# A feature basis of one operation each, and a product on 32x32 tiles, in a polynomial attention

### What is the reference?

```python
q = clip(q * 0.25, -1, 1); k = clip(k * 0.25, -1, 1)
tq = cheb_features(q, 11) * beta          # T_0 = 1, T_1 = x, T_m = 2 x T_(m-1) - T_(m-2)
tk = cheb_features(k, 11)
kv  = einsum("bhskm,bhsv->bhkmv", tk, v)  # sums over the tokens
out = einsum("bhsdm,bhdmv->bhsv", tq, kv) # the product
return out @ w_out.T
```

### Which lines change?

The features become other polynomials, each made by one operation: the squares (orders 2, 4, 8, 6, 10) on ScalarE with scale and bias inside, the products (orders 3, 5, 7, 9) on VectorE as (a - 0.5) * b. A fixed matrix `t` writes each Chebyshev polynomial as a combination of the new ones. It is applied to the small sums: a table of products of its entries, weighted with beta on GpSimd and added up on VectorE into `mix`, multiplies the turned sums, even and odd orders apart, with a reduction over the orders. The sums of both batches are turned out of PSUM as soon as the last is there, ahead of the mix of the first batch; the mix of the second batch and the last clip come behind the features of chunk 6. The mixed matrices stay 32 columns wide, and the product is issued as four matmuls of 32 rows by 32 columns for each 512 tokens and order: row group g writes column group g for the first 512 tokens and g + 1 for the second, into another bank. The output of the second 512 tokens thus comes out turned by 32 partitions, and a second copy of w_out with its rows turned alike is loaded for it.

```diff
+EVENS, ODDS = (0, 2, 4, 6, 8, 10), (1, 3, 5, 7, 9)
+MIX = len(EVENS) ** 2 + len(ODDS) ** 2
+SQUARES = (2, 4, 8, 6, 10)
+PRODUCTS = (3, 5, 7, 9)
+USE_ORDER = (0, 1, 2, 3, 4, 5, 8, 7, 6, 9, 10)
...
-                                   w[:, k, :], start=(k == 0), stop=(k == KD - 1))
+                                   w(i)[:, k, :], start=(k == 0), stop=(k == KD - 1))
...
-            project_and_add(nc, pe, mem, aT, w_out, lambda i: None, projected)
+            project_and_add(nc, pe, mem, aT, (lambda i: w_out) if layer == 0 else (lambda i: w_out[:, i % QT // 4]),
+                            lambda i: None, projected)
...
-    kv = a.take(2 * B * M * P).rearrange("p (o b m c) -> p o b m c", o=2, b=B, m=M)
-    turned_kv = a.take(M * 32).rearrange("p (m c) -> p m c", m=M)
+    kv = a.take(2 * B * M * 32).rearrange("p (o b m c) -> p o b m c", o=2, b=B, m=M)
+    turned_kv = a.take(4 * M * 32).rearrange("p (n m c) -> p n m c", n=4, m=M)
+    mixed_kv = a.take(M * 32).rearrange("p (m c) -> p m c", m=M)
+    table = a.take(MIX * M)
+    weighted = a.take(2 * MIX * M).rearrange("p (o x m) -> p o x m", o=2, x=MIX)
+    mix = a.take(2 * MIX).rearrange("p (o x) -> p o x", o=2)
+    terms = a.take(len(EVENS) ** 2 * 32)
     w_in = a.take(KD * 3 * D).rearrange("p (k n) -> p k n", k=KD)
-    mem.w_out = a.take(KD * D).rearrange("p (k n) -> p k n", k=KD)
+    mem.w_out = a.take(2 * KD * D).rearrange("p (h k n) -> p h k n", h=2, k=KD)
...
+            for o in range(2):
+                nc.gpsimd.tensor_tensor(weighted[:, o, :, :], table.rearrange("p (x m) -> p x m", x=MIX),
+                                        mem.beta[:, o, None, :].broadcast_to([P, MIX, M]),
+                                        ALU.mult).then_inc(table_weighted, 1)
...
-            def even(c, m):
-                n = 5 * c + m // 2
+            def square(c, m):
                 if m == 2:
                     act.wait_ge(clipped, pieces(c))
                 elif m in (4, 8):
-                    act.wait_ge(even_ready, 5 * c + m // 4)
+                    act.wait_ge(even_ready, squares(c, m // 2))
                 else:
-                    act.wait_ge(odd_ready, 4 * c + m // 4)
-                nc.scalar.activation(order(c, m), order(c, m // 2), ACT.Square).then_inc(squared, 1)
-                act.wait_ge(squared, n)
-                nc.scalar.activation(order(c, m), order(c, m), ACT.Identity, scale=2.0,
-                                     bias=mem.const[:, K_MINUS:K_MINUS + 1]).then_inc(even_ready, 1)
+                    act.wait_ge(odd_ready, products(c, m // 2))
+                half = order(c, m // 2)
+                if m in (4, 8):
+                    ins = nc.scalar.activation(order(c, m), half, ACT.Square, scale=2.0,
+                                               bias=mem.const[:, K_MINUS:K_MINUS + 1])
+                else:
+                    ins = nc.scalar.activation(order(c, m), half, ACT.Square, scale=1.0 if m == 2 else 4.0)
+                ins.then_inc(even_ready, 1)
...
-                for m in (6, 8, 10):
-                    even(c, m)
+                for m in (8, 6, 10):
+                    square(c, m)
...
-            def odd(c, m):
-                n = 4 * c + m // 2
-                lo = m // 2
+            def product(c, m):
+                even, other = {3: (2, 1), 5: (4, 1), 7: (4, 3), 9: (8, 1)}[m]
                 if m == 3:
                     dve.wait_ge(clipped, pieces(c))
-                if m in (3, 7):
-                    dve.wait_ge(even_ready, 5 * c + (m + 1) // 4)
-                if m > 3:
-                    dve.wait_ge(odd_ready, 4 * c + (m + 1) // 4 if m < 9 else 4 * c + 2)
-                nc.vector.tensor_tensor(order(c, m), order(c, lo), order(c, lo + 1), ALU.mult).then_inc(product, 1)
-                dve.wait_ge(product, n)
-                nc.vector.scalar_tensor_tensor(order(c, m), order(c, m), 2.0, order(c, 1), ALU.mult,
-                                               ALU.subtract).then_inc(odd_ready, 1)
+                if m == 7:
+                    dve.wait_ge(odd_ready, products(c, 3))
+                else:
+                    dve.wait_ge(even_ready, squares(c, even))
+                nc.vector.scalar_tensor_tensor(order(c, m), order(c, even), -0.5, order(c, other), ALU.add,
+                                               ALU.mult).then_inc(odd_ready, 1)
+            def turn_sums(b):
+                dve.wait_ge(used, 2 * b + 2)
+                for o in range(2):
+                    nc.vector.transpose(turned_kv[:, 2 * b + o, :, :].rearrange("p m c -> p (m c)"),
+                                        mem.ps[:, SUMS + 2 * b + o, 0:M * 32]).then_inc(sums_turned, 1)
             def assemble(b):
-                dve.wait_ge(used, 2 * b + 2)
-                block = mem.const[:, K_BLOCK:K_BLOCK + P]
+                block = mem.const[:, K_BLOCK:K_BLOCK + 32]
+                dve.wait_ge(sums_turned, 2 * b + 2)
                 for o in range(2):
-                    link(nc.vector.transpose(turned_kv.rearrange("p m c -> p (m c)"),
-                                             mem.ps[:, SUMS + 2 * b + o, 0:M * 32]))
-                    link(nc.vector.tensor_tensor(turned_kv, turned_kv,
-                                                 mem.beta[:, o, :, None].broadcast_to([P, M, 32]), ALU.mult))
-                    nc.vector.tensor_tensor(
-                        kv[:, o, b, :, :].rearrange("p m (g c) -> p m g c", g=G32),
-                        turned_kv[:, :, None, :].broadcast_to([P, M, G32, 32]),
-                        block.rearrange("p (g c) -> p g c", g=G32)[:, None, :, :].broadcast_to([P, M, G32, 32]),
-                        ALU.mult).then_inc(kv_ready, 1)
+                    for first, n, x0 in ((0, len(EVENS), 0), (1, len(ODDS), len(EVENS) ** 2)):
+                        t = terms[:, 0:n * 32 * n].rearrange("p (y c x) -> p y c x", y=n, c=32)
+                        g = mix[:, o, x0:x0 + n * n].rearrange("p (y x) -> p y x", y=n)
+                        own = turned_kv[:, 2 * b + o, first:M:2, :].rearrange("p x c -> p c x")
+                        link(nc.vector.tensor_tensor(t, g[:, :, None, :].broadcast_to([P, n, 32, n]),
+                                                     own[:, None, :, :].broadcast_to([P, n, 32, n]), ALU.mult))
+                        link(nc.vector.tensor_reduce(mixed_kv[:, first:M:2, :], t, AX.X, ALU.add))
+                    nc.vector.tensor_tensor(kv[:, o, b, :, :], mixed_kv, block[:, None, :].broadcast_to([P, M, 32]),
+                                            ALU.mult).then_inc(kv_ready, 1)
                     dve.wait_ge(kv_ready, 2 * b + o + 1)
             clip(0)
             for c in range(8):
-                odd(c, 3)
-                odd(c, 5)
+                product(c, 3)
+                product(c, 5)
                 if c == 0:
                     clip(1)
-                odd(c, 7)
-                if 1 <= c < 7:
+                product(c, 7)
+                if 1 <= c < 6:
                     clip(c + 1)
-                odd(c, 9)
-                if c in (2, 4):
-                    assemble(c // 2 - 1)
+                product(c, 9)
+                if c == 1:
+                    dve.wait_ge(table_weighted, 2)
+                    for o in range(2):
+                        link(nc.vector.tensor_reduce(mix[:, o, :], weighted[:, o, :, :], AX.X, ALU.add))
+                if c == 4:
+                    turn_sums(0)
+                    turn_sums(1)
+                    assemble(0)
+                if c == 6:
+                    assemble(1)
+                    clip(7)
...
+                pe.wait_ge(kv_ready, 2 * b + o + 1)
                 if c < 6:
-                    pe.wait_ge(kv_ready, 2 * o + 2)
+                    pe.wait_ge(sums_turned, 2 * o + 2)
                 else:
-                    pe.wait_ge(kv_ready, 2 * b + o + 1)
                     pe.wait_ge(o_kept, 2 * (c - 6) + 2)
-                for m in range(M):
+                for m in USE_ORDER:
                     if m == 1:
                         pe.wait_ge(clipped, pieces(c))
-                    elif m and m % 2 == 0:
-                        pe.wait_ge(even_ready, 5 * c + m // 2)
+                    elif m in SQUARES:
+                        pe.wait_ge(even_ready, squares(c, m))
                     elif m:
-                        pe.wait_ge(odd_ready, 4 * c + m // 2)
+                        pe.wait_ge(odd_ready, products(c, m))
                     for h in range(2):
-                        ins = nc.tensor.matmul(mem.ps[:, 2 * o + h, :], kv[:, o, b, m, :],
-                                               order(c, m)[:, h * N:(h + 1) * N], start=(m == 0), stop=(m == M - 1))
+                        for g in range(G32):
+                            rows, j = slice(32 * g, 32 * g + 32), (g + h) % G32
+                            ins = nc.tensor.matmul(mem.ps[32 * j:32 * j + 32, 2 * o + h, :], kv[rows, o, b, m, :],
```

(58 more changed lines are left out.)

### What does the profiler show before the change?

The page is one execution under the profiler, slowest core; times in us unless marked ns, Lnnn a source line. Parts: engine busy times, 40 slices in busy tenths (PEclk is TensorE's granted clock), DMA queues, the critical chain, the costliest instruction groups (busy, mean ns, idle before and its releaser), DMA issues. The chain is left out here.

```text
span 1502.0 us, 18445 instructions
## 1 busy us (share of the span) xinstructions
PE 1289.3 (86%) x5444; PEld 637.4 (42%) x5445; DVE 736.0 (49%) x1345; ACT 577.4 (38%) x1076; POOL 259.3 (17%) x256
## 2 busy tenths in 40 slices
PE   0768999998999997699946879943999999999996
PEld 0431233232323253455523334521666666666664
DVE  6538777877887236256648796273111111111111
ACT  0330667676767742033313875010222222222221
POOL 7001100000000003713342000003222222222211
PEclk9985999999999998899977999966999999999998
DMA  3282830333030040222240000025111122111661
GB/s 101 73 201 105 192 44 3 44 44 45 3 43 2 1 152 15 105 71 81 83 154 9 1 0 1 22 90 191 19 29 22 22 60 74 22 23 27 227 232 14
DMA packets 53330, 99.40 MB, mean 66 GB/s; under 512 B 7918, under 2 KB 37806, under 8 KB 50960
## 3 DMA queue, kind: packets, MB, share of 16 engines
q1 hardware_dynamic: 41600, 77.24, 18.2%
q0 software_dynamic: 11664, 21.32, 6.2%
HBM read 68.26 MB, written 31.20 MB: 66 GB/s over the span
## 5 line engine op out<-in xcount | busy, mean ns | idle before, releaser
L534 DVE TENSOR_REDUCE NM<-banks 128x1 f32<-128x1024 f32 x256 | 301.2, 1218 | 83.1 <-PE banks L579 83.0
L512 ACT ACTIVATE arena<-banks 128x512 f32<-128x512 f32 x512 | 269.1, 601 | 113.1 <-PE banks L612 113.0
L1441 PE MATMUL banks<-arena 128*128 x624 | 276.1, 595 | 0.0
L1381 DVE TENSOR_TENSOR arena<-arena,banks 128x1024 f32<-128x1024 f32 x39 | 47.6, 1221 | 323.1 <-ACT arena L1329 323.1
L579 PE MATMUL banks<-arena 96*128 96x512 bf16 x512 | 173.1, 414 | 16.3 <-PEq L214 13.1
L1465 PE MATMUL banks<-arena 128*128 x780 | 182.3, 381 | 2.1 <-DVE arena L1396 0.8
L1441 PEld LDWEIGHTS banks<-arena 128*128 128x128 f32 x624 | 116.2, 191 | 131.9 <-issue 131.9
L612 PE MATMUL banks<-arena 99*128 99x512 bf16 x512 | 153.4, 386 | 11.1 <-DVE NM L534 9.2
L1465 PEld LDWEIGHTS banks<-arena 128*128 128x128 f32 x780 | 145.0, 190 | 39.3 <-issue 23.2
L621 PE MATMUL banks<-arena 128*32 128x512 f32 x1024 | 147.9, 612 | 0.0
L1329 ACT ACTIVATE arena<-banks 128x512 f32<-128x512 f32 x78 | 42.3, 595 | 245.2 <-PE banks L1441 245.2
(11 more groups left out here) (206 smaller groups left out, 1308.6 us busy)
## 6 DMA issues: line engine op xcount, KB each, us to landing
arena<-in_gu SPq DMA_DIRECT2D x8, 2048.0 KB, 8.5
arena<-qk_parts SPq DMA_DIRECT2D x96, 128.0 KB, 6.3
arena<-in_dn SPq DMA_DIRECT2D x8, 1024.0 KB, 11.0
qk_parts<-arena SPq DMA_DIRECT2D x16, 384.0 KB, 2.5
rows<-const SPq DMA_DIRECT2D x1, 5304.0 KB, 23.4
arena<-rows SPq DMA_DIRECT2D x39, 136.0 KB, 2.1
arena<-in_w SPq DMA_DIRECT2D x1, 4608.0 KB, 14.2
arena<-parts SPq DMA_DIRECT2D x8, 512.0 KB, 7.7
```

The costliest lines, as they stand in the source:

```text
L512: nc.scalar.activation(mem.e[:, u % 4, j * N:(j + 1) * N], mem.ps[:, pair_of(unit_mod(s, qb, u)).start + j, :], ACT.Exp).then_inc(exp_done, 1)
L534: nc.vector.tensor_reduce(mem.NM[:, qb, mb:mb + 1], mem.ps[:, pair, :], AX.XY, ALU.max, negate=True).then_inc(ms_free, 1)
L1441: ins = nc.tensor.matmul(mem.ps[:, GU[0] + q, :], xgT[:, p, k, :], w[:, k, q * N:(q + 1) * N], start=(k == 0), stop=(k == KD - 1))
```

### How fast was the old version?

| | |
|---|---|
| time, median of 3 | 1500.29 us (1499.65 to 1503.06) |
| profiled execution: its time, its span | 1503.8 us, 1502.0 us |
| TensorE matmuls busy (PE) | 1289.3 us, 86% |
| VectorE busy (DVE) | 736.0 us, 49% |
| ScalarE busy (ACT) | 577.4 us, 38% |
| GpSimd busy (POOL) | 259.3 us, 17% |

### What was expected?

In the polynomial attention it took TensorE to wait for VectorE's features in the sum phase and to be the bound itself in the product phase. Terms -14, -30, +10 and +3 sum to -31: 1469 us, range 1450 to 1495.

### Faster or slower?

New time over old: 0.9748, so faster.

| | before | changed |
|---|---|---|
| time, median | 1499.97 us (1499.01 to 1503.06, 4 runs) | 1462.37 us (1461.00 to 1465.01, 4 runs) |
| profiled execution: time, span | 1503.8 us, 1502.0 us | 1461.0 us, 1459.2 us |
| TensorE matmuls busy (PE) | 1289.3 us | 1247.3 us |
| VectorE busy (DVE) | 736.0 us | 717.8 us |
| ScalarE busy (ACT) | 577.4 us | 533.3 us |

The ratio is 0.9748, with a 95% interval of 0.9726 to 0.9770: 37.6 us faster by the medians.

What follows compares the result with a forecast made beforehand.

Steps and rivals of the forecast that it cites:

- The product, -30: Polynomial attention's product phase: eight 32x32 tiles overlap at an estimated 65 ns an instruction, 11.4 us a product; 76 to 46 us.
- TensorE's waits for features while it makes the sums, -14: Sum phase: with half the feature operations removed, TensorE's waits of 13.7 us for VectorE should go, -14 us.
- The mix before the first product, +10: After the last sum: VectorE's clip, feature, four transposes and 4.9 us of mix leave TensorE idle about 10 us.
- Clock and edges, +3: After the idle time before the first product: a lower clock, and edges, cost 3 us.
- only four tiles overlapped: Product phase: only four tiles overlap, so the product stays at 76 us, time near 1498 us; chance about 0.15.
- tiles of different rows which write one bank take turns: Product phase: only the two PSUM banks overlap, the product doubles by 76 us, time 1576 us; chance 0.07.

### Why was the prediction right?

The kernel is 37.6 us faster (1499.97 to 1462.37; ratio 0.9748, 0.9726 to 0.9770) because the product runs on eight 32x32 tiles at once: its four instances take 40.4 us of TensorE in place of 76.1. With only the product cut into tiles, and the old features kept, the kernel took 1460.02 us, and the changed kernel 1460.97 in the same rounds. With all but the tiles, it took 1499.59 against 1500.77. So the tiles bring the gain, and the rest adds nothing to it that these runs show; beside the tiles it may cost a few us (the means of nine executions each are 1462.4 us with it and 1459.5 without).

The prediction was a sum of four terms, -30 - 14 + 10 + 3 = -31, to 1469 us with a range of 1450 to 1495. The mechanism of each was right, but for the clock, which the second left out; the sizes were off as follows.

- **The product, -30.** The prediction took 65 ns for an instruction, between the 77 ns of four tiles that the old sums showed and the 54 ns of perfect overlap of eight. Measured are 55 ns (9.67 us for 176), so that four products would take 38.7 us at that pace, -37.4. This is the term that was mis-sized, by 7.4 us. No row stood for the 65: the 77 ns are of 352 columns, where perfect overlap of four would be 74 ns (0.43 us for 512 columns, times 352/512, by four), and the same share of loss on 54 ns gives 56, an estimate from the rows of the kernel before. That eight tiles are needed is shown: when the second 512 tokens went to the same four tiles as the first, with as many instructions and the same weights and banks, a product took 19.09 us, as much as the uncut product's 19.05.
- **TensorE's waits for features while it makes the sums, -14.** The two waits, 5.76 us before the fourth key projection and 7.97 us before the last sum (the fourth, which the prediction calls the third), are gone but for 0.55. What was left out is the clock: the instructions behind those waits, in stretches with a granted clock of 0.87 and 0.83, had taken 9.13 and 6.63 us, and now take 7.14 and 4.94 at 1.00. Up to the end of the sums the gain is 16.9 us.
- **The mix before the first product, +10.** Measured 10.83 us, and the number owes something to luck, as two errors nearly cancel. The prediction had 4.9 us for the mix and its mask; they take 6.6 (867.34 to 873.96 us), mostly because the two multiplications need 1.8 and 1.9 ns an element, not the 1.15 of the old expansion. The clip, the feature and the four transposes, for which some 5 us were left, take 4.1 (863.24 to 867.34 us). Without the mix the wait is 4.70 us, and the stretch from the first sum to the output projection 8.5 us shorter.
- **Clock and edges, +3.** The first product, after the idle time, took 11.42 us in place of 9.67, and the stretch from 860 to 880 us had a granted clock of 0.74. The last product waited 1.78 us for ScalarE to empty its banks, held by a clip that stands behind the second mix. That is 3.5 us together.

The terms as measured are -37.4 - 16.9 + 10.8 + 3.5 = -40.0; the stretch from the first sum to the output projection fell by 39.2 us and the time, by the medians, by 37.6. The terms missed by 9.0 us, 7.4 of them in the product, and the forecast was high by 6.6. The second to fourth terms are -2.6 together. The run with the old product and all else changed has -2.5 in its stretch (133.6 us against 136.1), of like parts: -16.9 for the sums, 11.92 of wait, 2.5 for a slower first product, and no wait before the last. The cheaper basis is thus worth having only if its mix is off the path: without the mix the stretch is 88.3 us, with the tiles alone 97.2.

The wait before the first product also hangs on an order that the prediction took as given. By the program, the first product needs only the first batch's matrices, and the sums of that batch were complete at 845.56 us; VectorE, which idled for 5.5 us (3.01 and 2.52) between then and the clip at 863.24 us, turns and mixes them only behind the last sum. The kernel before made its matrices of the first batch from 859.06 us on, ahead of its last sum at 876.00. No run moved the first mix forward, so what that would give back is open.

Both named ways to a worse time fell. Had only four tiles overlapped, the time would be that of the run with four tiles, 1494.47 us, close to the 1498 foreseen. That tiles of different rows which write one bank take turns did not happen: the four tiles of each half write one bank, from four row groups into four column groups, and eight were at work at once. The Trainium skill, TensorEngine Tiling (Array Packing), section Restrictions and Gotchas, Gotcha 1, says that different row tiles can't access the same PSUM bank at the same time; the 55 ns an instruction speak against it for tiles that write different partitions of the bank. Its section Key Properties says that tiles work independently and in parallel; the trace agrees, with 55 ns an instruction where one takes 0.43 us.

The prediction did not ask whether the product needed the cheaper features to be fed. It does not: with two operations for each feature the products still ran 9.67 us each with no idle time before any, VectorE being busy 19.35 and 19.00 of 20 us meanwhile, which is close to its limit.

### What carries over to other kernels?

A block-diagonal product of 32x32 blocks was paid here by the number of different tiles at work, not by the work taken away: with one diagonal of tiles it cost as much as the full 128x128 product (19.09 us against 19.05), and a second stream on the next diagonal halved it (9.67 us). The rotation of the output's partitions that this brings was paid in the rows of the next weight, and the output projection took 14.11 us with it, 14.05 before. An algebraic saving that moves work to a small matrix has to be priced where that matrix is made: here the work stood alone between the last sum and the first product, and what the features gained (16.9 us) went back into that wait (10.83 us), the slower first product behind it and the wait before the last.

### What did the hardware show that was not expected?

- Eight tiles of 32x32 in float32 reached 55 ns for an instruction of 512 columns, 9.67 us for 176, an eighth of the 0.43 us for which one 128x128 instruction of 512 columns holds the array: no loss to issue or weight loads was to be seen.
- VectorE multiplied 1,152 elements in 2.09 to 2.20 us and 800 in 1.51 to 1.57 us where one operand is read across orders, 64 words apart in its innermost dimension; the old expansion, which also spreads its operands, took 1.63 us for 1,408. No run changed the stride alone, so that it is the cause was not tested.
- With the tiles alone VectorE was busy 38.35 of 40 us from 880 to 920 us and TensorE had no idle time from the first product on: from one product's start to the next, with a projection between them (9.67 and 3.70 us), 13.2 us pass, and the old features of a chunk take about 11 us of VectorE (eight operations of 1.22 us and the clip's 1.28), to which the second batch's matrices add 3.4 us once.
